# First maxima made inside the last input block, group loads issued earlier, and their transfer split over two queues

**Trace summary.** How to read it: one execution, slowest core, us unless ns; L and a number is a source line. 1 busy time by engine, 2 the same in 40 slices (tenths; PEclk the granted TensorE clock), 3 DMA queues, 4 the chain that set the end, 5 groups by cost and what they waited for, 6 DMA issues and landing times. The chain is left out here.

```text
span 1266.8 us, 18587 instructions
## 1 busy us (share of the span) xinstructions
PE 1124.6 (89%) x7036; PEld 766.5 (61%) x7036; DVE 715.8 (57%) x955; ACT 515.2 (41%) x1058; POOL 267.5 (21%) x260
## 2 busy tenths in 40 slices
PE   3999798778999999999999885774999999999996
PEld 1887686433555555555555334663887887887884
DVE  4856645567788788788787015993224324324324
ACT  3224132233777777777777643432111112111111
POOL 3624526300221111112121102662001001001001
PEclk9999998766999999999999777887999999999998
DMA  6356546523444544444440017873000200200200
GB/s 235 104 156 177 132 129 175 122 58 68 77 100 92 96 89 86 78 77 78 79 84 19 21 36 221 282 234 124 1 1 17 84 1 20 82 1 30 70 1 34
DMA packets 82522, 113.10 MB, mean 89 GB/s; under 512 B 24964, under 2 KB 42500, under 8 KB 82436
## 3 DMA queue, kind: packets, MB, share of 16 engines
q1 hardware_dynamic: 80612, 108.22, 33.2%
q10 hardware_dynamic: 1824, 3.70, 1.5%
HBM read 68.83 MB, written 42.21 MB: 88 GB/s over the span
## 5 line engine op out<-in xcount | busy, mean ns | idle before, releaser
L780 ACT ACTIVATE prob<-ps_s 128x512 f32<-128x512 f32 (+3 forms) x768 | 323.2, 496 | 174.1 <-PE ps_s L890 167.2
L802 DVE TENSOR_REDUCE neg<-ps_m 128x2 f32<-128x1024 f32 (+2 forms) x224 | 248.1, 1146 | 66.4 <-PE ps_m L855 37.3
L890 PE MATMUL ps_s<-q_op,k_op 50*128 50x512 f32 (+2 forms) x768 | 248.3, 455 | 26.1 <-ACT prob L780 13.5
L890 PEld LDWEIGHTS ps_s<-q_op,k_op 50*128 50x128 f32 x768 | 121.2, 195 | 130.3 <-ACT prob L780 60.8
L855 PE MATMUL ps_m<-k_op,q_op 48*128 48x512 f32 (+2 forms) x768 | 185.4, 421 | 11.3 <-DVE neg L802 8.3
L755 POOL TENSOR_SCALAR_AFFINE_SELECT prob<-prob 128x512 f32<-128x512 f32 x128 | 81.2, 634 | 432.9 <-ACT prob L780 432.8
L904 PE MATMUL ps_y<-prob,vg 128*17 128x512 f32 (+3 forms) x1536 | 154.8, 524 | 0.0
L1301 DVE TENSOR_TENSOR hf<-sl,ps_u 128x512 f32<-128x512 f32 (+1 forms) x44 | 30.2, 686 | 187.6 <-PE ps_u L74 187.6
L802 DVE TENSOR_REDUCE neg_far<-ps_m 128x4 f32<-128x512 f32 (+2 forms) x96 | 100.4, 1048 | 31.6 <-PE ps_m L860 30.1
L1370 PE MATMUL ps_d<-w_ffn_high,wp_high 128*128 128x512 f32 (+1 forms) x352 | 115.6, 391 | 0.0
L855 PEld LDWEIGHTS ps_m<-k_op,q_op 48*128 48x128 f32 x768 | 96.8, 198 | 30.0 <-DVE neg L802 22.7
(11 more groups left out here) (161 smaller groups left out, 1757.9 us busy)
## 6 DMA issues: line engine op xcount, KB each, us to landing
raw<-in_w_ffn SPq DMA_DIRECT2D x16, 520.0 KB, 5.8
y_heads<-y_sb SPq DMA_DIRECT2D x32, 256.0 KB, 2.1
k_op<-k_parts SPq DMA_DIRECT2D x28, 256.0 KB, 4.4
q_op<-q_parts SPq DMA_DIRECT2D x56, 128.0 KB, 4.9
v_groups<-v_out SPq DMA_DIRECT2D x16, 272.0 KB, 4.0
x<-in_x SPq DMA_DIRECT2D x4, 1024.0 KB, 7.6
q_parts<-part_h SPq DMA_DIRECT2D x16, 256.0 KB, 2.9
q_parts<-part_l SPq DMA_DIRECT2D x16, 256.0 KB, 2.9
```

Source lines behind the costliest of these rows:

```text
L780: act.activation(prob[:, v % NPROB, h, unit_cols(u)], ps_s[:, y % NS, unit_cols(u)], ACT.Exp, scale=D ** -0.5).then_inc(s_exp, 1)
L802: nc.vector.tensor_reduce(to[:, :, pairs[0]:pairs[-1] + 1, i - TT * c], scores, axis=AX.X, op=ALU.max, negate=True).then_inc(a_read, 1)
L890: nc.tensor.matmul(ps_s[:, y % NS, lo:BLK], k_op[buf][r, pair, j * P:(j + 1) * P], q_op[buf][r, c, pair, lo:BLK], start=True, stop=True)\
```

**Old kernel.**

- time, median of 3: 1271.32 us (1270.86 to 1271.98)
- the profiled execution: 1268.47 us, span 1266.8 us
- PE busy, over the span: 1124.6 us (89%)
- DVE, ACT, POOL busy: 57%, 41%, 21%
- mean granted clock of TensorE: 0.932
- input blocks end (last input matmul): about 232.3 us
- ScalarE idle behind the xT_h copies of the third and the fourth block: 10.0 us each
- first six maxima steps of group 0 on PE: 232.3 to about 236.5 us
- first main score: 247.15 us
- second turn; first score of columns 1: 264.75 us; 269.93 us
- exponentials of group 1 begin: 313.17 us
- granted clock 247.1 to 264.7; 269.8 to 313.2; 320 to 420 us: 0.50; 0.70; 1.00

**Task.**

```python
def _L0_attn_ref(x, w_attn, w_proj, adapter_wte, gating):   # H = 32 heads, hd = 16, T = 1024
    qkv = jnp.einsum('btc,oc->bto', x, w_attn)
    q, k, v = jnp.split(qkv, 3, axis=-1)
...
    q = _apply_rope(q, cos, sin)
    k = _apply_rope(k, cos, sin)
    scores = jnp.einsum('bhqd,bhkd->bhqk', q, k) / jnp.sqrt(jnp.asarray(hd, x.dtype))
    causal = jnp.tril(jnp.ones((T, T), bool))
    scores = jnp.where(causal, scores, jnp.asarray(-jnp.inf, x.dtype))
    attn = jax.nn.softmax(scores, axis=-1)
    y = jnp.einsum('bhqk,bhkd->bhqd', attn, v)
...
    ascores = jnp.einsum('bhqd,xhkd->bhqk', q, ak) / jnp.sqrt(jnp.asarray(C, x.dtype))   # 10 adapter keys
    ascores = gating[0] * jax.nn.softmax(ascores.astype(jnp.float32), axis=-1).astype(q.dtype)
    y = y + jnp.einsum('bhqk,xhkd->bhqd', ascores, av)
    y = y.transpose(0, 2, 1, 3).reshape(B, T, C)
    return jnp.einsum('btc,oc->bto', y, w_proj)

x = x + _layernorm(_L0_attn_ref(_layernorm(x), ...))
x = x + _layernorm(_L0_ffn_ref(_layernorm(x), ...))
```

**Change tried.** The loads of groups 0 and 1 on ScalarE's queue move from behind the second q/k pair to behind the copies of the transposed input. In the last input block the adapter's steps for tiles 1 to 3 are handed to the attention part, which puts two maxima steps of group 0 before each of them (`early`), six in all. The turn of group 0's columns 0 comes right behind the sixth maxima step instead of three later, and four maxima steps stand between each of group 0's two turns and the first scores of its columns (none did before). Group 0's first row goes out half on SyncE's and half on ScalarE's queue. SyncE's wait for all stores at the end of the input part moves to the load of group 8.

```diff
-        for s in range(2):
-            sp.wait_ge(parts_out[s], 16 * 4 * 2 * NB)
-            sp.wait_ge(v_stored[s], 16 * 2 * NB)
-            sp.wait_ge(ya_stored[s], 16 * 2 * NB)
...
+                if b == 1:
+                    act.wait_ge(op_const[half], 2)
+                    for s in range(2):
+                        act.wait_ge(parts_out[s], 16 * 4 * 2 * HB)
+                        act.wait_ge(v_stored[s], 16 * 2 * HB)
+                    load_group(act, d, operands, op_in, half)
...
-                    if b == 1 and step == (high_of, 1):
-                        act.wait_ge(op_const[half], 2)
-                        for s in range(2):
-                            act.wait_ge(parts_out[s], 16 * 4 * 2 * HB)
-                            act.wait_ge(v_stored[s], 16 * 2 * HB)
-                        load_group(act, d, operands, op_in, half)
...
                 weigh(0)
                 rope(3)
+                if n == NB - 1:
+                    left["adapter_center"], left["adapter_weigh"] = center, weigh
+                    break
...
+                if n == NB - 1:
+                    for pair in range(3):
+                        qk(pair)
+                    qk(3, (0,))
+                    a_scores(0)
+                    qk(3, (1,))
+                    left["values"], left["a_scores"], left["a_transpose"], left["a_values"] = \
+                        values, a_scores, a_transpose, a_values
+                    break
...
-            if k == last[0] + TURN:
+            if k == last[0] + (TURN if n else 0):
...
-    first_main = at[(0, "turn", 0)] + 1
-    first_steps = first_pattern(at[(0, "turn", 1)] + 1 - first_main, at[(2, LEAD)] - at[(0, "turn", 1)] - 1)
+    early = {tt: range(2 * tt - 2, 2 * tt) for tt in range(1, TT)}
+    first_main = at[(0, "turn", 0)] + 5
+    half_main = at[(0, "turn", 1)] + 5
+    first_steps = first_pattern(half_main - first_main, at[(2, LEAD)] - half_main)
...
+    def place_maxima(engine, n, c, s):
+
+        buf = n % NBUF
+        for part in range(2):
+            to = q_op[buf][64 * s + KQ + part:64 * s + KQ + part + 1, c]
+            engine.dma_start(to.bitcast(F32).rearrange("r p (i q) -> r (p i) q", q=P),
+                             row[8 * s:8 * s + 8, c, part]).then_inc(max_in[HB * buf + c], 16)
...
+            if n == NHG:
+                inputs_done(sp, "parts", "v_stored", "ya_stored")
...
+            for s in range(2) if n or c else range(1):
+                place_maxima(sp, n, c, s)
...
+        act.wait_ge(m_ready, 1)
+        place_maxima(act, 0, 0, 1)
         inputs_done(act, "high", "low", "scores", "v")
...
+        for tt in range(1, TT):
+            last_block["adapter_center"](tt)
+            last_block["adapter_weigh"](tt)
+            for g in early[tt]:
+                maximum(g)
+        inputs_done(dve, "centered")
+        nc.vector.memset(ps_y[:], 0.0).then_inc(pv_zero, 1)
         for g, entry in enumerate(order):
+            if g < len(early) * 2:
+                continue
...
+        values, a_scores = last_block["values"], last_block["a_scores"]
+        a_transpose, a_values = last_block["a_transpose"], last_block["a_values"]
+        a_scores(1)
+        a_transpose(0)
+        values(0)
         inputs_done(pe, "rope")
-        for g in range(first_main):
+        for tt in range(1, TT):
+            for g in early[tt]:
+                max_scores(g)
+            if tt + 1 < TT:
+                a_scores(tt + 1)
+            a_values(tt - 1)
+            a_transpose(tt)
+            values(tt)
+        a_values(TT - 1)
+        for g in range(2 * len(early), first_main):
```

More of the change, by code:

```diff
@@ L151, in stage_inputs @@
     op_const, op_in, mask_const, mask_in = op_sems
+    left = {}
     work = low.put("work", [P, 4096])
@@ L563, in _ @@
                     step[0](*step[1:])
-    return {"qk": (qk_ps[1], 2 * NB), "rope": (roped, 2 * NB), "rot": (rot, 2 * NB), "high": (high, 2 * NB),
-            "low": (low_made, 2 * NB), "parts": (parts_out, 16 * 4 * 2 * NB), "xn": (xT_ps, CC * NB), "v": (v_ps, TT * NB),
+    return left, {"qk": (qk_ps[1], 2 * NB), "rope": (roped, 2 * NB), "rot": (rot, 2 * NB), "high": (high, 2 * NB),
+            "low": (low_made, 2 * NB), "parts": (parts_out, 16 * 4 * 2 * NB),
+            "v_stored": (v_stored, 16 * 2 * NB), "ya_stored": (ya_stored, 16 * 2 * NB), "xn": (xT_ps, CC * NB), "v": (v_ps, TT * NB),
             "v_out": (v_ready, 2 * NB), "pT": (aT_ready, TT * NB), "ya": (ya_ps, TT * NB), "ya_out": (ya_ready, 2 * NB),
@@ L621, in first_pattern, with stage_attention @@
     return out + "M" * (behind - behind * (pairs - half - 1) // (pairs - half))
-def stage_attention(nc, block, ctx, semctx, passed, d, ident, projection, place, start, masks_of, operands, op_sems, done):
+def stage_attention(nc, block, ctx, semctx, passed, d, ident, projection, place, start, masks_of, operands, op_sems, last_block, done):
     (inv_const, max_in, a_ps, a_read, m_step, m_high, m_ready, s_ps, s_exp, masked, pv, pv_zero,
@@ L692, in maxima @@
         def maxima(n, c):
-            buf = n % NBUF
             sp.wait_ge(m_ready, HB * n + c + 1)
[L696 to L700, removed]
+            for s in range(2) if n or c else range(1):
+                place_maxima(sp, n, c, s)
         def store_y(n, c):
@@ L787, in _ @@
     def _(dve):
-        inputs_done(dve, "centered")
-        nc.vector.memset(ps_y[:], 0.0).then_inc(pv_zero, 1)
         def maximum(g):
@@ L1446, in build @@
             with ExitStack() as inputs:
-                done = stage_inputs(nc, block, inputs, ctx, passed, d, ident, minus_half, low, place, masks_of, operands,
-                                    op_sems)
+                last, done = stage_inputs(nc, block, inputs, ctx, passed, d, ident, minus_half, low, place, masks_of,
+                                          operands, op_sems)
             stage_attention(nc, block, stages, ctx, passed, d, ident, projection, place, place.start, masks_of, operands,
-                            op_sems, done)
+                            op_sems, last, done)
         w_all = [ctx.enter_context(nc.sbuf_tensor(f"w_ffn_{part}", [P, W_ALL], F32R)) for part in ("high", "low")]
```

**After the run.** Run time went down by 1.5%.

| | before | after |
|---|---|---|
| median | 1271.09 us (1270.08 to 1271.98, 4 runs) | 1252.26 us (1247.89 to 1256.06, 4 runs) |
| profiled execution | 1268.47 us, span 1266.8 us | 1256.06 us, span 1254.4 us |
| mean granted clock in it | 0.932 | 0.929 |

The ratio is 0.9851, 95% interval 0.9815 to 0.9887: 18.8 us faster. The profiled execution of after is the slowest of its four, and that of before, at 1268.47 us, is faster than all four timed runs of that kernel, so the two spans differ by only 12.4 us. Both have to be kept in mind when the two traces are compared.

The account below looks back on a forecast made before the run. TensorE was taken as the engine everything follows, standing still four times. First main score 19 us earlier, 5 us from the second wait for maxima and 1 us from one more step sum to 25 us: 1246 us, range 1237 to 1255.

Parts of the forecast that it names:

- 6.7 us per load, 13.4 us in all: Third and fourth input block: moving the adapter-delaying loads behind the transposed input's copies saves 6.7 us twice, 13.4 us.
- the fourth block ends near 223 us, with 4 us of maxima in it: Fourth input block: six maxima steps enter its gaps, costing TensorE about 4 us; it ends near 223 us instead of 232.3.
- two transfers per queue cost 1.4 us instead of 2.9: Group 0's first row after the turn: two transfers per queue cost about 1.4 us, where four cost 2.9 us.
- first main score 19 us earlier, and 6 us more from the second wait and one more step: Group 0: first main score near 228 us instead of 247.1; four steps in the second wait 5 us, one step more 1 us.
- fewer standstills could win some clock back, I count nothing: First group: fewer standstills could win back granted clock, 0.50 in the first wait; maxima on VectorE still bound it, so nothing counted.
- The strongest way to slower: Fourth block: maxima delay a_prob, TensorE idles, clock drops to 0.50, matmuls take 30 us longer, 1277 us; slower had chance 0.02.

**Why the prediction came out as it did.**

The forecast was 1246 us, with 1237 to 1255 us as its range, from a sum of 25 us; the kernel took 1252.3 us, 18.8 us less than before. The direction and the parts were right, and the sum is larger than the gain by 6 us, where the interval of the gain reaches from 14.4 to 23.5 us. The time lies within the range. The 0.95 for "faster" is borne out as far as the interval lies wholly below 1; for a gain of 2% or more it would have been far too sure, since 1.5% was measured and 1246 us itself is 2.0%.

**The main cause: work is no longer in the way of TensorE.** More than half of the gain are the loads. Thirteen DMA issues on ScalarE's queue, 8 to 9 us in all, stood ahead of the adapter's exponential in the third and the fourth input block, and TensorE waited 6.2 to 6.3 us for the weights behind it each time. In the fourth block of the kernel before, with the first and the last of the thirteen issues (start, us, operation, idle before it):

```profile
198.12 0.31 ACTq L130 DMA_DIRECT2D k_op<-k_parts  x1
...
206.71 0.45 ACTq L135 DMA_DIRECT2D vg<-v_groups  x1
207.20 0.47 ACT L335 ACTIVATE a_p<-a_p 128x320 f32<-128x320 f32 x1 [8.18 <-DMA q_parts<-part_l]
...
211.46 1.07 PE L544 MATMUL ps_t<-ident,a_prob 128*80 128x128 f32 x4 [6.22 <-DVE a_prob L449]
```

Behind the input copies they fall into 10 us in which ScalarE waits anyway. With this part alone the kernel was 10.8 us faster (ratio 0.9915 [0.9892, 0.9939]); with this part alone undone it was 8.0 us faster than before (0.9937 [0.9913, 0.9961]). The sum of the two is the whole. The 8.0 us come from the new order of group 0's maxima, most of them from the steps held ready for the two transfers of its rows: with these steps alone taken out the kernel took 1259.9 us, 6.7 to 7.6 us more. Moving SyncE's wait for the stores, alone, gave nothing (ratio 0.9997).

**The step "6.7 us per load, 13.4 us in all".** Right in the trace, where the third block went from 54.9 to 48.2 us and TensorE's waits for the weights, over both blocks, from 12.6 to 1.0 us. Part of each 6.7 us is clock: the granted clock was 0.94 over each of the two blocks before and is 1.00 now. With the loads alone moved the time gained less, 10.8 us. The interval reaches up to 13.7 us, so the missing 2.6 us can be chance; the profile of this kernel lost 6.5 us to falls of the granted clock in later groups, and that of before nothing there.

**The step "the fourth block ends near 223 us, with 4 us of maxima in it".** Right, a little pessimistic: the block's last input matmul ends at 224.1 us in a profile that started 3.1 us late. Matmuls of the six steps are busy for 3.4 us of it, and the block is 2.3 us longer than with the loads alone moved (49.2 and 46.9 us). Put behind the block instead, the same six steps moved the first main score by 4.6 us, since VectorE, which had time for their 6.0 us inside the block, is what bounds them outside.

**The step "two transfers per queue cost 1.4 us instead of 2.9".** Right for the issues and wrong for the scores, which gained nothing: with all four on SyncE's queue the first score came 55.0 us after the fourth block's first copy, as with two queues, and the kernel took 1250.8 us. With two queues the issues were done 1.4 us sooner, and the row was not there sooner. Each issue took 0.85 to 1.06 us on two queues at once and 0.78 us on one. The Trainium skill says in DMA: Bandwidth & Descriptors, section Issuing engines are not separate DMA queues, that transfers started by any engine run on the same 16 DMA engines, and that issuing from several at once saves only the time of issuing. The trace agrees as far as it goes: 1.4 us of issuing were saved, and nothing beyond them.

**The step "first main score 19 us earlier, and 6 us more from the second wait and one more step".** Right as a total in the two profiles, since the stretches that the change touches won 24.8 us up to group 1's first exponential: 20.3 us up to the first score and 4.4 us behind it, where 19 (13.4 of them for the loads) and 6 were forecast. The shares are to be read with care. A first score 17 us earlier is worth little by itself: with no maxima steps held for the two transfers it came just as early, and yet the kernel took 1259.9 us, 7.6 us more than the changed one. The reading that fits is that in group 0 it counts how long VectorE and TensorE stand still while maxima have to be made: in the first wait for the row VectorE was busy for 1.2 of 5.4 us before and is busy for 5.2 of 5.8 us now, and the held steps fill two such gaps of 5 us.

**The step "fewer standstills could win some clock back, I count nothing".** Right where it was meant: between the first score and group 1 the granted clock stayed low (0.61 over 61.6 us, before 0.63 over 66.0 us). Further on, where the change touches no instruction, the changed kernel's profile lost clock: three times in groups 9 to 12 the same 124 matmuls took 17.2 to 17.3 us instead of 15.6, at a mean granted clock of 0.90 instead of 1.00, 4.8 us in all. The kernel that differs only in that its first row goes out on one queue has these three dips in the same groups. The two profiles with the schedule of before (the kernel before, and the one with only SyncE's wait for the stores moved) have none in groups 1 to 13. The first of these agreements counts for less than it seems: TensorE came to full speed 23.9 us after the start in the changed kernel and 23.8 us in the one with one queue, and from there the granted clock fell and rose at the same times within 0.2 us up to 690 us, so the two are hardly independent draws. But the second profile of the schedule of before came to full speed at 23.9 us too, and has no dip there. Of the other kernels, the one with the loads alone moved has four, one of them in group 10 as here, two have two each in other groups, and the one with the maxima behind the block none. So with the same start, what lies ahead of these groups decided in one pair of profiles whether they have dips; how often the dips come from one execution to the next no run here shows.

**The 6 us between the sum and the gain.** They stay open. The dips are one candidate, and that they cost the median anything is not shown: the kernel with one queue had all three in its profile and took 1250.9 us in that execution, less than the changed kernel's median. Chance of the medians is the other. The four executions of the changed kernel lie between 1247.9 and 1256.1 us, and the kernel with one queue, which the times do not tell apart from it, had a ratio of 0.9832 [0.9798, 0.9866], up to 25.7 us faster, which holds the sum of 25.

**Chance in the two profiles.** Their spans differ by 12.4 us, not 18.8, apart from the dips for three reasons. The profile of before reached the third block 3.1 us earlier, at 123.5 us, where the seven others took 126.1 to 128.1 us. The profile of the changed kernel passed the products behind the last maxima in 20.7 us at a granted clock of 0.60, where that of before and five others took 18.0 to 18.5 us, among them the kernel with one queue; a second profile of the schedule of before took 20.7 us there too, and had a span of 1276.8 us. Both come and go with the same schedule, and are therefore not costs of the change. The 2.1 us behind them, in the last products, projection and feed-forward, go the same way: from the last copy of y to the end the eight profiles take 513.3 to 516.3 us, 513.6 us in the kernel that differs from the changed one only in the queue.

**The strongest way to slower**, late adapter weights and a low clock through the fourth block, did not happen: in the rest of the fourth block, from the first of the early maxima on, TensorE was busy in 19.3 of 19.3 us with the maxima inside, at a clock of 1.00.

**What to carry to other kernels.**

Look for DMA issues in an engine's program ahead of an operation that another engine waits for, and move them into a wait that this engine has anyway; two such moves gave 10.8 us here with no change in the work. Where a row has to travel before its first use, hold back steps that depend on nothing of it and put them into the gap: without them, what the change won beyond the loads shrank from 8 us to 1 or 2, which the runs do not tell from nothing. And compare two single profiles only stretch by stretch: here 12.4 us of difference were 24.8 us won, less 4.8 us of clock dips and 7.6 us of chance.

**What the runs showed of the hardware.**

At the start, the first matmul begins at 18.8 us in both profiles, with the same instructions before it, but the time at which TensorE comes to full speed differs. Windows of the kernel before:

```profile
18.80:21.20 2.40, 2.40 (x6) 0.78 (x7) 2.25 (x1) 0.64 (x2) 0.00 (x0) 1.00 1.07 347
21.20:23.60 2.40, 2.40 (x11) 1.16 (x10) 0.00 (x0) 0.58 (x1) 0.00 (x0) 1.00 0.88 324
```

and of the changed one:

```profile
18.80:21.20 2.40, 2.38 (x6) 0.78 (x7) 2.27 (x1) 0.67 (x2) 0.00 (x0) 1.00 1.07 350
21.20:23.60 2.40, 2.40 (x7) 0.79 (x6) 0.00 (x0) 0.00 (x0) 0.00 (x0) 1.00 0.90 330
```

In the second window the one began 11 matmuls and the other 7, so the first was at 2.4 GHz for part of it already. (The column of the granted clock says 1.00 in all four; here the matmuls are the better witness: one with 512 columns takes 0.63 us at first and 0.39 to 0.40 us behind the change of speed, which comes at 21.3 us in the kernel before and at 23.9 us in the changed one.) The Trainium skill says in TensorE: Matmul & The Clock Gate, section What's actually happening, that the clock gate's window runs freely and does not start anew with a kernel, and that this moves the transition by 500 ns either way. The trace agrees that it moves between executions of the same instructions; here it moved by 2.6 us, and the measurement decides.

The granted clock can fall with TensorE at work. In the dips of the changed kernel TensorE was busy in 16.9 of 17.2 us, and from 320 to 680 us of that profile it never stood still for longer than 0.33 us.
